# The same new order of units in layer 0, and transposed queries leave PSUM four banks at a time

### Which function is being tuned?

```python
def _L0_conv_ref(x, w_qkv, w_out, b_out):      # 4 heads of 32
    qkv = jnp.einsum('bhwc,cf->bhwf', x, w_qkv).reshape(B, n, 3, HEADS, DIM_HEAD)
    q, k, v = (qkv[:, :, i].transpose(0, 2, 3, 1) for i in range(3))
    q = jax.nn.softmax(q, axis=-2) * SCALE
    k = jax.nn.softmax(k, axis=-1)
    context = jnp.einsum('bhdn,bhen->bhde', k, v)
    out = jnp.einsum('bhde,bhdn->bhen', context, q)
    return jnp.einsum('bhwc,cd->bhwd', out, w_out) + b_out
x = x + _L0_conv_ref(_gn(x), ...)
x = x + _L1_conv_ref(_gn(x), ...)   # a 3x3 convolution for offsets, then bilinear sampling
x = x + _L2_conv_ref(_gn(x), ...)
x = x + _L3_conv_ref(_gn(x), ...)
```

### What was edited?

Layer 0's units come in a new order on PE, ACT and DVE, and the sets of banks that they use change: the two halves of the keys and of the values use different sets, turned keys use the first. Transposed queries are copied by one instruction over four banks where four copied one bank each. POOL normalises both halves of the queries. The sums are added in halves. The bias comes in one load that the first matmuls do not wait for; layer 1's tables are loaded in layer 0. The identity transposes go from 5 to 3 rounds at the start and from 8 to 1 at layer 1's start, and 3 rounds are put at layer 0's end. In the diff, cut:

```diff
-            for q in range(Q):
-                sp.dma_start(bo[quadrant(q), :], b_out).then_inc(s["w_loaded"], 16)
+            sp.dma_start(bo[:], b_out).then_inc(s["b_loaded"], 16)
+            for tile, table in const["later"]:
+                sp.dma_start(tile, table).then_inc(const["later_loaded"], 16)
...
-            for g in range(G):
-                pool.wait_ge(s["q_rec"], 2 * g + 1)
-                pool.wait_ge(s["q_exp"], 2 * g + 1)
-                nc.gpsimd.tensor_tensor(qs[:, 0], qs[:, 0], qrec[:, 0].unsqueeze(2).broadcast_to([P, Q * 4 * HEADS, DH]),
+            for n in range(2 * G):
+                half = n % 2
+                pool.wait_ge(s["q_rec"], n + 1)
+                pool.wait_ge(s["q_exp"], n + 1)
+                nc.gpsimd.tensor_tensor(qs[:, half], qs[:, half],
+                                        qrec[:, half].unsqueeze(2).broadcast_to([P, Q * 4 * HEADS, DH]),
                                         ALU.mult).then_inc(s["q_normed"], 1)
...
             def keys(g, half):
                 pe.wait_ge(s["xn_ready"], g + 1)
-                if half == 1:
-                    pe.wait_ge(s["k_max"], 2 * g + 1)
-                elif g > 0:
-                    pe.wait_ge(s["v_copied"], 2 * g)
+                if g > 0:
+                    pe.wait_ge(s["v_copied"], 2 * g - 1 + half)
+                if half == 0 and g > 1:
+                    pe.wait_ge(s["y_added"], 2 * (g - 1))
                 for q in range(Q):
-                    mm = pe.matmul(psum[:, q, :], w3[quadrant(q), HID:2 * HID],
+                    mm = pe.matmul(psum[:, Q * (1 - half) + q, :], w3[quadrant(q), HID:2 * HID],
...
                 if half == 0:
                     pe.wait_ge(s["k_max"], 2 * g + 2)
                 else:
-                    pe.wait_ge(s["v_copied"], 2 * g + 1)
+                    pe.wait_ge(s["q_shifted"], 2 * g + 1)
                 points(g, half, 0, lambda q: w3[quadrant(q), 0:HID]).then_inc(s["q_done"], 1)
             def values(g, half):
-                pe.wait_ge(s["q_shifted"], 2 * g + half + 1)
-                pe.wait_ge(s["wv_copied"], 1)
-                points(g, half, 0, lambda q: wv[quadrant(q)].rearrange("p h c -> p (h c)")).then_inc(s["v_done"], 1)
+                if half == 1:
+                    pe.wait_ge(s["t_exp"], 2 * g + 2)
+                elif g > 0:
+                    pe.wait_ge(s["gw_scaled"], g)
+                else:
+                    pe.wait_ge(s["wv_copied"], 1)
+                    pe.wait_ge(s["row_copied"], 1)
+                points(g, half, Q * (1 - half), lambda q: wv[quadrant(q)].rearrange("p h c -> p (h c)"))\
+                    .then_inc(s["v_done"], 1)
...
             def row(g):
                 pe.wait_ge(s["k_neg"], g + 1)
                 if g > 0:
-                    pe.wait_ge(s["qt_copied"], 2 * Q * g)
+                    pe.wait_ge(s["qt_copied"], 2 * g - 1)
...
                 if half == 1:
                     pe.wait_ge(s["t_exp"], 2 * g + 1)
                 else:
+                    pe.wait_ge(s["q_shifted"], 2 * g + 2)
                     pe.wait_ge(s["row_copied"], g + 1)
-                    if g > 0:
-                        pe.wait_ge(s["y_added"], g)
-                points(g, half, Q, lambda q: w3[quadrant(q), HID:2 * HID], more=True)
+                points(g, half, 0, lambda q: w3[quadrant(q), HID:2 * HID], more=True)
                 for q in range(Q):
-                    mm = pe.matmul(psum[:, Q + q, :].rearrange("p (j k) -> p j k", k=HID), ones[quadrant(q), :],
...
                 pe.wait_ge(s["t_exp"], 2 * g + 2)
                 pe.wait_ge(s["v_copied"], 2 * g + 2)
+                if g + 1 < G:
+                    pe.wait_ge(s["qt_copied"], 2 * g + 2)
...
             def turn_queries(g, half):
                 pe.wait_ge(s["q_normed"], 2 * g + half + 1)
-                if half == 0:
-                    pe.wait_ge(s["t_exp"], 2 * g + 2)
+                if half == 0 and g + 1 < G:
+                    pe.wait_ge(s["k_max"], 2 * g + 3)
+                if half == 0 and g + 1 == G:
+                    pe.wait_ge(s["y_added"], 2 * g)
+                if half == 1:
+                    pe.wait_ge(s["qt_copied"], 2 * g + 1)
+                if half == 1 and g + 1 < G:
+                    pe.wait_ge(s["row_copied"], g + 2)
+                if half == 0 and g + 1 == G:
+                    pe.wait_ge(s["gw_scaled"], G)
                 for q in range(Q):
-                    if half == 0 and q == Q - 1:
-                        pe.wait_ge(s["gw_scaled"], g + 1)
-                    if half == 1:
-                        pe.wait_ge(s["qt_copied"], 2 * Q * g + q + 1)
                     for j in range(4):
-                        mm = pe.transpose(psum[:, Q + (q + 1) % Q, j * P:(j + 1) * P],
+                        mm = pe.transpose(psum[:, Q + q, j * P:(j + 1) * P],
                                           qs[:, half, HEADS * (4 * q + j):HEADS * (4 * q + j + 1), :], const["ident"][:])
-                    mm.then_inc(s["qt_done"], 1)
-            def sums(g):
+                mm.then_inc(s["qt_done"], 1)
+            def sums(g, half):
                 pe.wait_ge(s["gw_scaled"], g + 1)
-                pe.wait_ge(s["qt_copied"], 2 * Q * (g + 1))
-                for half in range(NH):
-                    for q in range(Q):
-                        mm = pe.matmul(psum[quadrant(q), Q + 1 + half, :], gw[:, q, :], qt[:, q, half * BANK:(half + 1) * BANK],
-                                       start=True, stop=True)
+                if g + 1 < G:
+                    pe.wait_ge(s["v_copied"], 2 * (g + 1) + 1)
+                pe.wait_ge(s["qt_copied"], 2 * g + half + 1)
+                for q in range(Q):
+                    mm = pe.matmul(psum[quadrant(q), (Q + 1 if g + 1 < G else 0) + half, :], gw[:, q, :],
+                                   qt[:, q, half * BANK:(half + 1) * BANK], start=True, stop=True)
                 mm.then_inc(s["y_done"], 1)
             pe.wait_ge(const["loaded"], const["count"])
-            keep_warm(pe, psum[:, 0, :], const, 5)
+            keep_warm(pe, psum[:, 0, :], const, 3)
             pe.wait_ge(s["w_loaded"], LOADS)
             for h in range(HEADS):
                 mm = pe.matmul(psum[:, Q + h, 0:C], wvt[C * h:C * h + C, :], wo[C * h:C * h + C, :], start=True, stop=True)
             mm.then_inc(s["wv_done"], 1)
             pe.wait_ge(s["set"], 3)
             pe.wait_ge(s["wv_copied"], 1)
-            keys(0, 0)
-            keys(0, 1)
-            queries(0, 0)
-            row(0)
-            turned_keys(0, 0)
-            values(0, 0)
-            turned_keys(0, 1)
-            queries(0, 1)
-            values(0, 1)
-            for g in range(1, G):
+            for g in range(G):
                 keys(g, 0)
-                context(g - 1)
                 keys(g, 1)
-                turn_queries(g - 1, 0)
+                if g > 0:
+                    turn_queries(g - 1, 0)
                 queries(g, 0)
-                turn_queries(g - 1, 1)
-                sums(g - 1)
+                row(g)
+                if g > 0:
+                    turn_queries(g - 1, 1)
+                queries(g, 1)
+                if g > 0:
+                    context(g - 1)
+                turned_keys(g, 0)
                 values(g, 0)
-                row(g)
-                queries(g, 1)
-                turned_keys(g, 0)
+                turned_keys(g, 1)
+                if g > 0:
+                    sums(g - 1, 0)
+                    sums(g - 1, 1)
                 values(g, 1)
-                turned_keys(g, 1)
             context(G - 1)
             turn_queries(G - 1, 0)
             turn_queries(G - 1, 1)
-            sums(G - 1)
+            sums(G - 1, 0)
+            sums(G - 1, 1)
+            keep_warm(pe, psum[:, 7, :], const, 3)
         @block.scalar
         def _(act):
...
-                act.copy(v[:, half, :, 0:DH], first.rearrange("p q (k c) -> p (q k) c", c=DH)).then_inc(s["v_copied"], 1)
+                act.copy(v[:, half, :, 0:DH], (second, first)[half].rearrange("p q (k c) -> p (q k) c", c=DH)).then_inc(s["v_copied"], 1)
...
-                act.activation(ke[:, half].rearrange("p q j k -> p (q j k)"), second.rearrange("p q n -> p (q n)"), ACT.Exp)\
+                act.activation(ke[:, half].rearrange("p q j k -> p (q j k)"), first.rearrange("p q n -> p (q n)"), ACT.Exp)\
...
             def copy_queries(g, half):
-                for q in range(Q):
-                    act.wait_ge(s["qt_done"], 2 * Q * g + Q * half + q + 1)
-                    if g > 0:
-                        act.wait_ge(s["y_done"], g)
-                    act.copy(qt[:, q, half * BANK:(half + 1) * BANK], psum[:, Q + (q + 1) % Q, :]).then_inc(s["qt_copied"], 1)
+                act.wait_ge(s["qt_done"], 2 * g + half + 1)
+                if g > 0:
+                    act.wait_ge(s["y_done"], 2 * g)
```

(155 more changed lines are left out.)

### What does the profiler show before the change?

One profiled execution on the slowest core, in us unless ns is written; L12 is line 12 of the kernel. 1 busy time (PEld: TensorE's weight loads), 2 busy tenths in 40 slices (PEclk: granted clock), 3 DMA queues, 4 the chain that ended last, 5 costly groups with the idle time before them and its releaser, 6 DMA issues. The chain is left out here.

```text
span 902.7 us, 18458 instructions
## 1 busy us (share of the span) xinstructions
PE 706.7 (78%) x8126; PEld 315.8 (35%) x8126; DVE 596.0 (66%) x507; ACT 384.4 (43%) x407; POOL 260.0 (29%) x147
## 2 busy tenths in 40 slices
PE   5576665796568989988998655799987996994976
PEld 3454444663111212212221233344446325431332
DVE  3676875453589988989898743463334264559885
ACT  0433544031377878878887121412111220497000
POOL 1201101123787787787776420100000000000000
PEclk8687898898889999999999987799999887997989
DMA  3000000149788898899885333000002122000112
GB/s 111 1 3 3 1 3 2 46 121 254 203 225 220 208 230 219 212 223 224 209 204 133 65 39 52 29 0 0 1 0 54 40 70 116 1 0 0 47 46 93
DMA packets 42618, 83.68 MB, mean 93 GB/s; under 512 B 23083, under 2 KB 26630, under 8 KB 42191
## 3 DMA queue, kind: packets, MB, share of 16 engines
q1 hardware_dynamic: 40050, 76.58, 33.8%
q0 software_dynamic: 2112, 4.98, 1.9%
q10 hardware_dynamic: 384, 1.05, 0.6%
HBM read 66.07 MB, written 12.32 MB: 87 GB/s over the span
## 5 line engine op out<-in xcount | busy, mean ns | idle before, releaser
L651 POOL TENSOR_SCALAR l_ramp<-l_ramp 128x1024 f32<-128x1024 f32 x64 | 178.9, 2797 | 64.1 <-ACT l_ramp L809 64.0
L906 DVE SCALAR_TENSOR_TENSOR l_prod<-l_ramp,psum 128x2048 f32<-128x2048 f32 x64 | 146.3, 2286 | 26.1 <-PE psum L735 14.5
L1093 PE MATMUL psum<-l2a_context,l2a_tz 128*128 128x496 f32 (+3 forms) x240 | 101.8, 587 | 14.8 <-DVE l2a_tz L1034 14.8
L735 PE MATMUL psum<-l_ramp,l_xs 32*32 32x512 f32 x2048 | 75.4, 611 | 32.3 <-DVE l_prod L906 27.1
L822 ACT ACTIVATE l_ramp<-l_ramp,l_shift 128x1536 f32<-128x1536 f32 x64 | 100.3, 1568 | 0.0
L898 DVE TENSOR_SCALAR l_ramp<-psum 128x1024 f32<-128x1024 f32 x64 | 78.0, 1219 | 8.9 <-PE psum L706 8.9
L809 ACT ACTIVATE l_ramp<-psum 128x1024 f32<-128x1024 f32 x64 | 65.6, 1025 | 36.9 <-PE psum L714 36.9
L1093 PEld LDWEIGHTS psum<-l2a_context,l2a_tz 128*128 128x128 f32 x240 | 46.5, 194 | 69.5 <-issue 54.6
L746 PE MATMUL psum<-l_prod,l_rsum 128*32 128x512 f32 x512 | 67.8, 606 | 1.5 <-DVE l_prod L906 1.5
L1515 POOL MEMSET l_half_one<- 128x1 f32 x1 | 0.1, 100 | 186.6 <-POOLq L973 186.6
L43 PE MATMUL psum<-c_ident 128*128 128x128 f32 x288 | 42.8, 321 | 11.1 <-PEq L60 4.8
(11 more groups left out here) (231 smaller groups left out, 1113.9 us busy)
## 6 DMA issues: line engine op xcount, KB each, us to landing
l_ramp<-l_rows SPq DMA_DIRECT2D x256, 192.0 KB, 4.2
l_c<-l_terms SPq DMA_DIRECT2D x8, 480.0 KB, 7.3
l_terms<-l_split SPq DMA_DIRECT2D x16, 192.0 KB, 5.1
x<-in_x_dram SPq DMA_DIRECT2D x4, 512.0 KB, 6.5
l_images<-l_ramp POOLq DMA_DIRECT2D x16, 128.0 KB, 3.8
l_rows<-l_prod SPq DMA_DIRECT2D x16, 128.0 KB, 6.5
l_xw<-l_images POOLq DMA_DIRECT2D x4, 512.0 KB, 4.9
l_xr<-x SPq DMA_DIRECT2D x16, 128.0 KB, 2.8
```

The costliest lines, as they stand in the source:

```text
L651: nc.gpsimd.tensor_scalar(both, both, 1.0, None, ALU.min).then_inc(s["clipped_singles"], 1)
L735: mm = pe.matmul(sums_ps[C * j:C * j + C, i, :], xs[C * i:C * i + C, g % 2, q, Q * sel + j, :], ramp1[C * i:C * i + C, n % (AHEAD + 1), j, ...
L906: dve.scalar_tensor_tensor(prod[:, n // Q % 2, n % Q].rearrange("p i n -> p (i n)"), ramp0[:, n % RING, :], 1.0, sums_ps.rearrange("p i n ...
L1093: mm = pe.matmul(out[:, :, lo:hi], tz[:, cg, ROWS[l] + reach + d, :, :], context[:, l % 2, cg, :, lo + d:hi + d], start=(d == 0), stop=(d ...
```

### What were the times without the change?

| | |
|---|---|
| time, median of 3 runs | 909.21 us (907.49 to 909.67) |
| the profiled execution | 904.53 us, span 902.7 us |
| busy in the span | PE 706.7, DVE 596.0, ACT 384.4, POOL 260.0 us |
| layer 0, first key maximum of groups 0, 1, 2, 3 | starts at 15.25, 46.93, 82.00, 116.48 us |
| layer 0, last group's context, statistics after it | 150.67 us, done at 165.74 us |
| layer 1's block | starts at 167.46 us |
| keep-warm transposes at the very start | x40 records in 7.54 us |
| one exp of 128x2048 (ACT, L297) | 1.88 us |
| one shift or maximum of 128x2048 (DVE) | 2.29 us each, a shift unit has both |
| turned keys, second part (PE, L192) | 1.04 us |
| keys, one half (PE, L147) | 1.14 us or 2.09 us |
| normalising half of the queries | DVE 2.28 us, POOL 3.64 us |

### What happened to the run time?

The edit saved 3.5% of the run time.

The changed kernel takes 879.95 us (median of 4 runs, 869.7 to 883.51) where the kernel before takes 909.07 us in the same rounds: a ratio of 0.9653, 95% interval 0.9584 to 0.9722. In later rounds it took 884.72 us against 904.21 us, ratio 0.9761 (0.9684 to 0.9838). The forecast was 885 us, range 876 to 896. A ratio is taken over fast runs alone (those within 1.5% of their kernel's fastest) and a median over all, so the two can differ.

What follows compares the result with a forecast made beforehand. Layer 0's groups were taken as bound by a VectorE-TensorE chain, with no engine full. Gains and losses, 15 + 4.7 - 1.5 - 1.4 + 8.3 = 25 us, off 909.2 gave 884, rounded to 885 us, range 876 to 896.

Steps and rivals of the forecast that it cites:

- A group of layer 0 is a chain of VectorE and TensorE, not a full engine: Layer 0: no engine is full; TensorE waits for VectorE to release the one set of four banks, then VectorE waits for TensorE.
- Groups 1 to 3 take 29.5 us each, group 0 takes 33: Layer 0, first key maximum to the next: 34.5 us falls to 29.5, giving back 15 us; group 0 loses 1.5 from 31.7.
- the forecast's sum of 28 us for that clock: Layer 0 group: the chain's remaining units and ten hand-overs add to 28 us at 2.4 GHz, 35 with TensorE at 1.2 GHz.
- The tail stays near 15 us, because there are fewer copies: End of layer 0: fewer copies, but keys no longer overlap them, so the time stays near 15 us.
- The first keys come 4.7 us earlier: Start of layer 0: first keys no longer wait for the bias load, landed at 13.2; they start near 9.3, gaining 4.7 us.
- The closing transposes hold the block by 1.4 us: End of layer 0: TensorE's new closing transposes, 24 records of 0.19 us, hold the block about 1.4 us.
- Layer 1's first convolution gains 8.3 us in its block: Start of layer 1: 64 transposes delayed the convolution to 177.67 though data was ready about 169; with 8 left, 8.3 us gained.
- The sum of 25 us carries to the end: Whole kernel: layer 1's later loop has a fixed rhythm, so the 25 us gain carries to the end, 909.2 to 884.
- The strongest way to slower, a half clock in layer 0 and the convolutions: All layer 0 at 1.2 GHz costs 20 us, two convolutions 20 more: about 925 us; chance of slower overall 0.03.

### Why the prediction held, and which of its terms did not

The main cause of the gain is the new order of units in layer 0, with the sets of PSUM banks that go with it. At the start of layer 1's first convolution, the traces give this account:

- The bias in one load, early tables and fewer identity transposes alone: 10.2 us earlier (177.60 to 167.35).
- GpSimd's second product on top: 6.0 us (to 161.38).
- The new order with its sets of banks and the halved sums on top, transposed queries still copied bank by bank: 17.0 us (to 144.35). The last product of layer 1 moved by 18.6 us.
- The four-bank copies on top: 6.1 to 7.3 us later again (150.49 and 151.70).

Each is one trace. The order was not run apart from its banks and the halved sums.

- *A group of layer 0 is a chain of VectorE and TensorE, not a full engine.* Right, with a qualification: work taken off VectorE counts too. VectorE was busy 25.4 us of 35, and moving its product of 2.28 us to GpSimd alone shortened layer 0 by 7.4 us; with the order left as it was, the groups stayed at 31.6 to 32.9 us. With the order changed too they took 27.6 to 31.3 us (copies bank by bank).
- *Groups 1 to 3 take 29.5 us each, group 0 takes 33.* They took 31.4, 29.0, 27.8 and 29.4 us in one trace of the changed kernel and 30.3, 27.5, 27.8 and 31.3 in another. The gain from the first maximum to the last context was 17.7 and 18.5 us, not 13.5. In the last group TensorE was at 2.4 GHz throughout, and the forecast's sum of 28 us for that clock is near the measured 27.8 (to the context, where the sum has the next keys). The 29.5 had an allowance for the slow clock that the last two groups did not need; before, the granted clock was 0.84 and 0.90 there, and now it is 0.94 to 1.00. The Trainium skill says on "TensorE: Matmul & The Clock Gate", Part 1, that the clock is throttled by default and that activity releases it; these rows agree: TensorE's longest pauses in these two groups were 4.3 and 3.6 us before and 2.6 and 2.0 us in the first trace of the change, and the clock rose.
- *The tail stays near 15 us, because there are fewer copies.* This is the step that failed. It took 19.0 us in one trace and 20.6 in the other, where 15.1 stood before. One copy of four banks (1.87 us) is shorter than four copies in a row (2.05 us before), but no transpose of the second half starts before it has ended, so TensorE stood still for 2.05 us, and the sums wait for the second copy in the same way. With the copies put back to one bank each, the tail took 13.3 us. Of the difference of 5.7 and 7.3 us, the waits are 2.7 and 2.9. The rest is a slower TensorE, which the forecast did not have in the tail at all: 16 transposes took 2.83 to 3.65 us where 1.94 is their time at full clock. The granted clock had fallen to 0.50 in the context, before the first of these copies. With copies bank by bank it fell there too, but was back at 1.00 before the transposes. What sets this was not tried. The context began after a wait of 2.08 us, but the kernel before had one of 2.00 us there and kept a clock of 1.00 from 151 to 165 us. In the inner groups the same copies cost nothing that the traces show: there VectorE's shift is the longer leg.
- *The first keys come 4.7 us earlier.* Right: 4.65 and 4.2 us. Not all of it is the load: with the early bias load in the old order the first maximum still stood at 11.8 to 12.5 us, where VectorE takes the next group's statistics first, against 10.6 and 11.0.
- *The closing transposes hold the block by 1.4 us.* Wrong by its whole size. They end at 148.42 us, GpSimd's last step at 148.77, and the block follows the last statistics by 1.7 us in both kernels. With these transposes left out, layer 1's first matmuls took 1.6 us more.
- *Layer 1's first convolution gains 8.3 us in its block.* Right: it starts 1.4 us behind the block instead of 10.1, so 8.7 us.
- *The sum of 25 us carries to the end.* At the first convolution 27.1 us had come together (25.9 in the later trace). That this is near 25 is in part luck: the groups gave 4.2 us more than forecast and the closing transposes cost 1.4 us less, while the tail took 3.9 us more. At the last product of layer 1 it was 25.8 and 24.3 us. Behind it nothing in the code differs, yet the eight traces have 397.0 to 412.5 us for that stretch. That is the likely reason why the medians say 29.1 us in one set of rounds and 19.5 us in the other.
- *The strongest way to slower, a half clock in layer 0 and the convolutions,* did not come: the first two convolutions took 9.74 us each. A granted clock of 0.50 came in part of layer 0's tail.

### What carries over to other kernels?

Before costing a larger copy by its own duration, ask who waits for its first part: merging four copies into one saved nothing in the groups, where other work hid them, and cost 2.7 to 2.9 us of waiting in the tail, where the producer needed the first bank back. A chain between two engines was shortened by an order in which the second half of a phase has its own banks; at 17.0 us that was worth more than taking work off the busier engine (6.0 to 7.4 us). When layers behind the change vary by more than the effect, compare the start of a fixed instruction just behind the changed part, not the total.

### What did the runs show of the hardware that was not expected?

Unchanged layers move the total by more than most changes would, and the clock with them in part: the same code after layer 1's last product took 397.0 us in one trace and 412.5 us in another (granted clock in that stretch 0.90 and 0.88; another trace with 0.88 took 406.1 us), and runs of the kernel before lay between 891.4 and 910.4 us. And the context's 256 records carry a pause in the middle with no releaser in the profile. In the last group it took 1.1 to 2.4 us in the eight traces. Here, in the changed kernel with copies bank by bank, PE stands still from 130.43 to 131.58 us:

```profile
127.90 2.53 PE L214 MATMUL psum<-l_v,l_ke 128*32 128x33 f32 x165 [2.08 <-ACT l_v L296]
131.58 0.99 PE L214 MATMUL psum<-l_v,l_ke 128*32 128x33 f32 x91 [1.15 <-issue]
```

The pause stands at the same record in every trace of one order (behind record 165 of 256 in the last group of the new order, 163 in the old). In each of the eight traces one packet of 0.02 MB on the profile's instruction queue moves 0.2 to 1.5 us before it. Both point to the loading of code, but this was not tried.
